# Re-ordered element-wise work, PSUM operands and a new order of seven products in a gated block

### What is the reference?

```python
x = x + tanh(g_xattn[0]) * attention(layernorm(x), ctx)   # 16 heads, 64 keys per batch
h = layernorm(x)                                          # x: (4, 512, 512)
gate = silu(qlinear(h, wq_gate, s_gate))                  # integer weights minus 128, 1408 columns
up   = qlinear(h, wq_up, s_up)
x = x + tanh(g_ffn[0]) * qlinear(gate * up, wq_down, s_down)
```

### What was edited?

The products of a block are made in the order P1 P2 P6 P5 P7 P3 P4, and their readers follow it. GpSimd adds its part of the second gate before it makes the second parts of the block before. P4's sum and the second Silu go to PSUM, and so do the scaled results of the down tiles. A row tile of a duo is normalised in four pieces, three of them of use to VectorE from PSUM or as a row for the split. VectorE takes over some of the weight sums from GpSimd, and GpSimd makes its own later. The softmax sums lie in a bank of scores, so that scores wait for the inverses. In the transition, each set of row sums stands one down tile later, and the down tiles use banks 0 and 1. A small Silu activation stands ahead of the feed-forward part.

```diff
--- before.py
+++ after.py
@@ -165,8 +165,6 @@
             n = OPERANDS.index(o)
             return xn_both[:, (n + 1) * HALF:(n + 2) * HALF] if n < 3 else x2_sums[:, (n - 3) * HALF:(n - 2) * HALF]
 
-        b12_row = xn_both[:, 0:HALF]
-
         def hi_rows(a, b):
             return x2_rows[:, a:b]
 
@@ -274,7 +272,7 @@
             return psum[:, (i % 2) * HL:(i % 2 + 1) * HL]
 
         warm_ps = psum[:, 2048:2560]
-        row_sum = psum[:, 2048:2048 + 2 * H].rearrange("p (m h) -> p m h", m=2)
+        row_sum = psum[:, 0:2 * HL].rearrange("p (m n) -> p m n", m=2)[:, :, 0:H]
 
         def out_ps(t):
             return psum[:, 3072 + (t % 2) * 512:3072 + (t % 2) * 512 + D]
@@ -285,18 +283,22 @@
         p1_ps, p2_ps, p6_ps, p5_ps, p7_ps, p3_ps, p4_ps = (bank(i) for i in range(7))
 
         def down_ps(i):
-            return bank(7 - i % 2)
+            return bank(i % 2)
 
         def last_ps(n):
 
-            return (bank(0), down_ps(DUO - 1))[n]
+            return (bank(2), down_ps(DUO - 1))[n]
+
+        silu2_ps = bank(7)
+        b12_ps = psum[:, 2048 + HALF:2048 + 2 * HALF]
+        below_ps = psum[:, 2560:2560 + 2 * HALF]
 
 
         worst = part_max[0:1, 0:4]
 
 
         names = ["g_up", "exp_scale", "v_up", "v_down", "tanh_x", "tanh_f",
-                 "attn_gain", "t0", "t1", "h_bound", "h_up", "gate_k", "up_k", "down_k"]
+                 "attn_gain", "t0", "t1", "h_bound", "h_up", "gate_k", "up_k", "down_k", "t_silu"]
 
         def s1(name):
             i = names.index(name)
@@ -449,7 +454,7 @@
             return x_res[:, bass.ds(t, 1), :].rearrange("p a n -> p (a n)")
 
         X1, X = 0, 1
-        S1_STEPS, S2_STEPS, S3_STEPS, S4_STEPS = 6, 5, 3, 7
+        S1_POOL, S2_POOL, S3_POOL, S4_STEPS = 4, 3, 3, 7
 
         def a11(a):
             return w_span(0, a)
@@ -716,17 +721,17 @@
                     pool.wait_ge(piece_cast, PPW + 4)
                     sum_of_weights(s1_parts[0:3], ALU.add)
                 elif t == 10:
-                    pool.wait_ge(piece_cast, 2 * PPW)
-                    sum_of_weights(s1_parts[3:], ALU.add)
-                    pool.wait_ge(weight_sums, S1_STEPS)
-                    sum_of_weights(s2_parts[0:1], ALU.subtract)
-                elif t == 11:
-                    sum_of_weights(s2_parts[1:3], ALU.subtract)
+                    pool.wait_ge(piece_cast, PPW + 5)
+                    sum_of_weights(s1_parts[3:4], ALU.add)
                 elif t == 12:
+                    pool.wait_ge(weight_sums, 4)
+                    pool.wait_ge(s1_rest, 2)
+                    sum_of_weights(s2_parts[2:3], ALU.subtract)
+                elif t == 13:
                     sum_of_weights(s2_parts[3:], ALU.subtract)
-                elif t == 13:
+                elif t == 14:
                     sum_of_weights(s3_parts[0:1], ALU.subtract)
-                elif t == 14:
+                elif t == 15:
                     sum_of_weights(s3_parts[1:], ALU.subtract)
 
             normalisation(X, 0, TPB)
@@ -744,6 +749,8 @@
             for t in range(1, NT):
                 if t == 1:
                     normalisation(X, TPB, TPB)
+                elif t == 11:
+                    normalisation(X1, 0, DUO)
                 if t + LAG < NT:
                     second_part_of_rows(t + LAG, (t + LAG) % 2)
                 probabilities(t, t % 2)
@@ -751,8 +758,6 @@
                     normalisation(X, 2 * TPB, TPB)
                 elif t == 8:
                     normalisation(X, 3 * TPB, TPB)
-                elif t == 11:
-                    normalisation(X1, 0, DUO)
                 elif t >= NT - TPB:
                     second_part_of_duo_rows(t - (NT - TPB))
                 weight_sums_of_period(t)
@@ -765,7 +770,8 @@
                 pool.wait_ge(attn_ready, NT)
                 pool.wait_ge(ffn_scales_ready, 1)
                 pool.wait_ge(piece_cast, PIECES)
-                pool.wait_ge(weight_sums, S1_STEPS + S2_STEPS + S3_STEPS)
+                pool.wait_ge(weight_sums, S1_POOL + S2_POOL + S3_POOL)
+                pool.wait_ge(s2_begun, 2)
                 pool.wait_ge(s4_step, S4_STEPS)
                 nc.gpsimd.memset(zeros, 0.0).then_inc(zeros_ready, 1)
                 for n in range(PIECES):
@@ -792,11 +798,11 @@
             def duo(p):
                 for j in range(JCH):
                     n = p * JCH + j
-                    if j:
-                        second_parts_of_hidden(n - 1)
                     pool.wait_ge(u2_ready, n + 1)
                     pool.wait_ge(p5_copied_again, n + 1)
                     nc.gpsimd.tensor_tensor(gate2_sb, gate2_sb, u2_sb, ALU.add).then_inc(gate2_begun, 1)
+                    if j:
+                        second_parts_of_hidden(n - 1)
                     pool.wait_ge(u3_ready, n + 1)
                     nc.gpsimd.tensor_tensor(hid_sb[1][n % 2], hid_sb[1][n % 2], u3_sb, ALU.add).then_inc(up2_ready, 1)
                     if p == 0 and 2 <= j < 4 + NEWTONS:
@@ -863,9 +869,9 @@
             nc.scalar.activation(s1("tanh_x"), gx[:, :], ACT.Tanh).then_inc(tanh_ready, 1)
             nc.scalar.activation(s1("tanh_f"), gf[:, :], ACT.Tanh).then_inc(tanh_ready, 1)
 
-            def normalise(dst, t):
-
-                return nc.scalar.activation(dst, x_tile(t), ACT.Identity, scale=ln_scale[:, bass.ds(t, 1)],
+            def normalise(dst, t, d0=0, d1=D):
+
+                return nc.scalar.activation(dst, x_tile(t)[:, d0:d1], ACT.Identity, scale=ln_scale[:, bass.ds(t, 1)],
                                             bias=ln_bias[:, bass.ds(t, 1)])
 
             def rows(n, t, m, fresh=False):
@@ -930,19 +936,27 @@
                 if n == 0:
                     act.wait_ge(x_lo_ready, NT)
                 else:
-                    act.wait_ge(x2_lo_ready, 2 * n)
+                    act.wait_ge(x2_lo_ready, 2 * n - 1)
                     act.wait_ge(t_ready, n)
-                for k in range(2):
-                    normalise(xn[k], p * DUO + (1 - k) * TPB + i).then_inc(x2_norm_ready, 1)
+                if n == TPB:
+                    act.wait_ge(u3_ready, JCH)
+                    act.wait_ge(gate2_ready, JCH)
+                above, below = p * DUO + TPB + i, p * DUO + i
+                normalise(b12_ps, above, 0, HALF).then_inc(x2_norm_ready, 1)
+                normalise(row_of("b22"), above, HALF, D).then_inc(x2_norm_ready, 1)
+                normalise(xn[1], below).then_inc(x2_norm_ready, 1)
+                normalise(below_ps, below).then_inc(x2_norm_ready, 1)
 
             def first_part_of_duo_rows(n):
                 if n:
                     act.wait_ge(x2_loaded[0], 16 * n)
-                act.wait_ge(x2_norm_ready, 2 * n + 2)
+                act.wait_ge(x2_norm_ready, 4 * n + 4)
                 nc.scalar.activation(hi_rows(0, OWN_W), xn_both[:, HALF:], ACT.Copy).then_inc(x2_hi_ready, 1)
 
             def first_part_of_duo_sums(n):
                 act.wait_ge(t_ready, n + 1)
+                if n:
+                    act.wait_ge(x2_lo_ready, 2 * n)
                 nc.scalar.activation(hi_rows(OWN_W, ROWS_W), x2_sums[:, :], ACT.Copy).then_inc(x2_hi_ready, 1)
 
             act.wait_ge(exp_scale_ready, 1)
@@ -960,6 +974,9 @@
                     first_part_of_duo_rows(i - (NT - TPB))
                     first_part_of_duo_sums(i - (NT - TPB))
 
+            act.wait_ge(tanh_ready, 2)
+            nc.scalar.activation(s1("t_silu"), s1("tanh_f"), ACT.Silu)
+
             def first_parts_of_hidden(n):
                 for d in range(2):
                     act.wait_ge(hidden_ready[d], n + 1)
@@ -970,6 +987,7 @@
                     n = p * JCH + j
                     act.wait_ge(p1_filled, n + 1)
                     if n:
+                        act.wait_ge(u2_ready, n)
                         act.wait_ge(gate1_ready, n)
                     nc.scalar.activation(p1_sb, p1_ps, ACT.Copy).then_inc(p1_copied, 1)
                     if j:
@@ -978,14 +996,18 @@
                     if n >= 2:
                         act.wait_ge(h_lo_ready[1], n - 1)
                     nc.scalar.activation(hid_sb[1][n % 2], p5_ps, ACT.Copy).then_inc(p5_copied, 1)
-                    act.wait_ge(p2_filled, n + 1)
+                    act.wait_ge(p5_refilled, n + 1)
                     nc.scalar.activation(gate2_sb, p5_ps, ACT.Copy).then_inc(p5_copied_again, 1)
                     if n == 0:
                         act.wait_ge(ffn_scales_ready, 1)
                     act.wait_ge(gate1_ready, n + 1)
                     nc.scalar.activation(gate1_sb, gate1_sb, ACT.Silu, scale=sg[:, j:j + 1]).then_inc(silu_ready[0], 1)
                     act.wait_ge(gate2_ready, n + 1)
-                    nc.scalar.activation(gate2_sb, gate2_sb, ACT.Silu, scale=sg[:, j:j + 1]).then_inc(silu_ready[1], 1)
+                    if n == 0:
+                        act.wait_ge(x1_ready, NT + 1)
+                    else:
+                        act.wait_ge(hidden_ready[1], n)
```

(86 more changed lines are left out.)

### What does the profiler show before the change?

The page is one execution under the profiler, slowest core; times in us unless marked ns, Lnnn a source line. Parts: engine busy times, 40 slices in busy tenths (PEclk is TensorE's granted clock), DMA queues, the critical chain, the costliest instruction groups (busy, mean ns, idle before and its releaser), DMA issues.

```text
span 497.3 us, 6337 instructions
## 1 busy us (share of the span) xinstructions
PE 464.8 (93%) x2202; PEld 224.6 (45%) x2202; DVE 329.8 (66%) x503; ACT 250.5 (50%) x330; POOL 261.8 (53%) x277
## 2 busy tenths in 40 slices
PE   8969999989999999999679999997879999997997
PEld 6614388434444444444224444443324444443444
DVE  1746898763898876759887776666362677775323
ACT  3566967525457544646341766665340566665000
POOL 0000004167767568889980689877432477777000
PEclk9989999999999999999979999999979999999999
DMA  8993023934569867656765000000775000000111
GB/s 282 420 367 163 0 87 105 285 76 86 105 171 188 180 165 163 148 127 129 139 107 95 1 0 2 0 1 2 153 153 139 21 1 0 1 1 0 47 60 65
DMA packets 89903, 52.64 MB, mean 106 GB/s; under 512 B 81553, under 2 KB 82065, under 8 KB 88465
## 3 DMA queue, kind: packets, MB, share of 16 engines
q1 hardware_dynamic: 89584, 52.10, 40.4%
q10 hardware_dynamic: 288, 0.16, 0.1%
HBM read 28.13 MB, written 4.19 MB: 65 GB/s over the span
## 4 chain that ended last, share of the span: by engine, by line
PE 30%; POOL 29%; ACT 12%; DVE 12%; issue 9%; DMA 5%; SPq 1%; DVEq 0%; ACTq 0%; POOLq 0%
PE psum L1593 11%; PE psum L1541 7%; POOL work L799 6%; POOL v_region L789 4%; PE psum L1526 4%; PE psum L1488 4%; DMA v_region<-in_wo 4%; POOL spare L684 3%; DVE work L1326 3%; POOL work L690 3%; DVE work L1323 3%; POOL g_region L789 2%; ACT g_region L824 2%; POOL x_rows L701 2%; ACT g_region L966 2%
## 5 line engine op out<-in xcount | busy, mean ns | idle before, releaser
L1561 PE MATMUL psum<-v_region,g_region 128*128 128x512 f16 x544 | 123.3, 379 | 0.7 <-issue 0.7
L1541 PE MATMUL psum<-v_region,work 128*128 (+1 forms) x384 | 88.7, 390 | 8.0 <-DVE x_res L1208 7.7
L1561 PEld LDWEIGHTS psum<-v_region,g_region 128*128 128x128 f16 x544 | 53.1, 98 | 65.2 <-issue 1.2
L1526 PE MATMUL psum<-g_region,work 128*128 (+1 forms) x360 | 80.0, 379 | 1.3 <-DMA work<-x_parts 1.3
L1541 PEld LDWEIGHTS psum<-v_region,work 128*128 128x128 f16 x384 | 38.3, 100 | 56.5 <-issue 13.9
L1593 PE MATMUL psum<-g_region,v_region 128*128 128x512 f16 (+1 forms) x246 | 59.3, 374 | 3.8 <-DVE spare L1356 3.8
L1526 PEld LDWEIGHTS psum<-g_region,work 128*128 128x128 f16 x360 | 35.1, 98 | 44.1 <-DMA work<-x_parts 1.8
L684 POOL TENSOR_TENSOR spare<-work,spare 128x1024 f16<-128x1024 f32 x16 | 34.5, 2159 | 18.7 <-ACT spare L898 18.7
L1593 PE MATMUL psum<-g_region 128*128 128x512 f16 x128 | 35.5, 379 | 7.6 <-POOL v_region L789 6.5
L799 POOL TENSOR_TENSOR work<-work 128x512 f32<-128x512 f32 x22 | 27.9, 1269 | 25.4 <-ACT work L982 25.4
L868 ACT ACTIVATE work<-x_res,ln_bias,ln_scale 128x512 f32<-128x512 f32 x32 | 24.9, 803 | 28.3 <-POOL x_rows L701 13.3
(11 more groups left out here) (145 smaller groups left out, 790.4 us busy)
## 6 DMA issues: line engine op xcount, KB each, us to landing
work<-in_wffn SPq DMA_DIRECT2D x15, 512.0 KB, 4.7
x_res<-in_wq SPq DMA_DIRECT2D x4, 1024.0 KB, 16.6
out<-spare SPq DMA_DIRECT2D x15, 256.0 KB, 2.0
g_region<-in_wkcq SPq DMA_DIRECT2D x4, 768.0 KB, 15.8
v_region<-in_wo SPq DMA_DIRECT2D x3, 1024.0 KB, 15.8
x_res<-in_x SPq DMA_DIRECT2D x3, 1024.0 KB, 5.2
g_region<-in_wqr SPq DMA_DIRECT2D x4, 384.0 KB, 14.4
g_region<-in_wkckv SPq DMA_DIRECT2D x1, 1024.0 KB, 6.3
```

The lines of the kernel that those rows point to most:

```text
L1526: last = nc.tensor.matmul(scores_ps(k)[:, n * 512:(n + 1) * 512], xt[:, m, sx, c, :], g_at(sy, c, b, n), start=c == 0 and sx + sy == 0, st ...
L1541: last = nc.tensor.matmul(out_ps(k), pt[:, m, sx, q, :], v_at(q, sy, b), start=q == 0 and sx + sy == 0, stop=q == PAIRS - 1 and sx == 1)
L1561: last = nc.tensor.matmul(ps, blocks(w, c), operand(o, sx, c), start=begin and c == 0 and (sx, w) == terms[0], stop=end and c == 1 and (sx ...
```

### What were the times without the change?

| what | value |
|---|---|
| median of 3 runs | 498.23 us (495.93 to 499.42) |
| profiled execution, its time / span | 499.28 us / 497.3 us |
| TensorE busy | 464.8 us (93%) |
| VectorE / ScalarE / GpSimd busy | 329.8 / 250.5 / 261.8 us |
| TensorE's mean granted clock | 0.982 |
| VectorE's add of a PSUM operand, 512 columns (L1348) | 688 ns, 22 times |
| GpSimd's gate add, 512 columns (L799) | 1269 ns, 22 times |
| ScalarE's normalisation, 512 columns (L868) | 803 ns |

### What happened to the run time?

The edit cost 2.3% of the run time.

The changed kernel takes 509.94 us as the median of 4 runs (508.07 to 511.84), against 498.83 us of the kernel before beside it: a ratio of 1.0232, interval 1.0172 to 1.0291. It is 11 us slower, where 481 us was forecast. The profiled execution has a span of 508.6 us and took 510.43 us.

What follows compares the result with a forecast made beforehand. It took TensorE to set the feed-forward part's end, held back by a 6.43 us element-wise loop per block. Terms 5 + 4 + 2 + 5 = 16 us off 498.2, and about a microsecond more, give 481 us, 473 to 491 in 8 of 10 cases.

Steps and rivals of the forecast that it cites:

- the loop is cut: Feed-forward blocks: GpSimd's gate add ahead of the second parts cuts the 6.43 us loop, leaving GpSimd about 4.9 us; gain 5 us.
- The strongest other side: Scores' wait for inverses binds, one microsecond or more in each of fourteen tiles, later operand transposes eating boundary gains; near 502 us.
- The chance of 0.03 for slower: Whole kernel: probability given to a result slower by over 1%, beside 0.91 for faster and 0.06 for within 1%.
- The transition between the duos: Between the duos: TensorE's 4.8 us wait for VectorE's scaling shrinks with sums one tile later and rows begun sooner; 4 us back.
- The clock's term of 2 us: Behind the wait between the duos: 2 of the 2.5 us that the 0.83 clock costs in 15 us come back.
- The attention's end: Attention's end: TensorE's 7.7 us wait for residuals, which stand behind VectorE sums, shrinks; 5 us back, clock included.

### Why was the prediction wrong: a new loop in place of the one that was cut?

**The main cause.** The kernel went from 498.8 to 509.9 us because GpSimd now makes the second parts of the block before between its gate add and its up add, where it made them ahead of both. With GpSimd's old order put back in the changed kernel, and nothing else, it took 491.24 us (ratio to the kernel before 0.9873); with the new order alone in the kernel before, 526.57 us (1.0574). So this order alone turns a gain of 6 us into a loss of 11.

**The step that failed: "the loop is cut".** The prediction found that a block's element-wise work came round every 6.43 us, against about 6.0 us of TensorE, by a chain over GpSimd's second parts, its gate add and VectorE's first hidden product. It argued that the gate add, once put ahead of the second parts, cuts this loop and leaves GpSimd only 4.9 us of work per block, for a gain of 5 us. The first loop was indeed cut. But it was the load of GpSimd that was added up, and not the dependences of each of its operations in the new order. The up add (1.24 us) now has both second parts (2.23 us) between the gate add and itself. The second hidden product needs it, ScalarE rounds that product before it copies P5 of the next block, and the next gate add needs those copies. In the changed kernel's trace this turn is 7.29 us: gate add 1.27, second parts 2.23, up add 1.24, VectorE's product 0.76, and some 1.8 us in ScalarE's three operations with hand-overs. TensorE started 56 matmuls in 15 us instead of 72, and the product phases (11 blocks each) grew from 66.5 us to 73.7 and 74.5 us. The forecast gain of 5 us came out as a loss of roughly 19 us: 15.3 us in the product phases and 3.7 us behind the second one, where TensorE waits 1.1 us longer for second parts and then runs at a granted clock of 0.88 for 15 us, with 1.00 before.

**That it is the up add's place, and not the gate add's,** was shown by moving it alone: with the order gate add, up add, second parts, the changed kernel took 482.77 us. The turn was 6.06 us, the wait for GpSimd at the duos' ends 2.3 us instead of 8.3 us (6.5 us in the kernel before), and both product phases 66.47 us. In this kernel the forecast gain of 5 us from a cut loop is there, as 4.2 us less waiting. Its time is near the 481 us forecast, but it isn't the kernel of the diff.

**The strongest other side was the wrong one.** The prediction saw the danger in scores that wait for a tile's inverses, ending near 502 us. That wait came to 1.6 us in two places; the transpose that this side also feared cost 3.2 us at the last probabilities. Neither made the kernel slower. The chance of 0.03 for slower left out that an engine's new order is a new dependence for everything placed later.

**The transition between the duos was sized fairly.** Forecast: 4 us from the scaling no longer standing behind row sums, and 2 us of clock. TensorE's 4.8 us wait there vanished, and the stretch from the first down tile to the next product went from 49.7 to 44.8 us, although the wait for second parts in it was 4.1 us instead of 3.5. The clock's term of 2 us hardly came in: the granted clock was 0.86 in the 15 us behind the wait, against 0.83 before, a mix of the levels 1.2 and 2.4 GHz. By the traces the new GpSimd order lost it: with the old order put back in the changed kernel the stretch took 42.2 us, and with the up add first 41.3 us, both at a granted clock of 1.00 throughout, so that all of the 6 us forecast was there.

**The attention's end was forecast about right, and waits ahead of it took a part back.** Up to the first product 2.8 of the 5 us came (267.0 instead of 269.8 us). The last block of scores began at 233.16 instead of 231.54 us, with the 1.6 us of waits for inverses ahead of it; from there to the first product TensorE took 33.8 us instead of 38.2, a gain of 4.4 us. The waits for residuals fell from 7.7 to 1.2 us, but the last transposes of probabilities became a wait of 3.2 us. The two kernels that differ from the changed one only in GpSimd's order run the same operations up to the first product and reached it at 265.1 and 263.5 us, so single traces spread by 3.5 us here. Part of the gain can be seen at one kind of operation: VectorE's row sums of 256 columns, one of them 2.05 us beside GpSimd with both operands in SBUF, took 0.41 to 0.42 us each with one operand in PSUM, also beside GpSimd's work. The Trainium skill, SBUF — State Buffer, section "SBUF: two separate sides", names the shared port pair that such an operation then leaves to GpSimd; the trace agrees. That these sums alone brought the residuals forward wasn't tested.

**The products' order is not the cause.** With it alone in the kernel before, the kernel took 500.19 us, 0.5% more than before (interval 0.2 to 0.8%), and TensorE had no wait for VectorE's adds inside the blocks. Whether those 0.5% are the order's stays open.

### What carries over to other kernels?

When an operation is moved ahead on an in-order engine, write out the chain of every operation that it passes and of every one that stays behind, until it closes on itself in the next turn. In this kernel the longest such turn set the pace, and not the engine's busy time: GpSimd was busy 9.46 of 15 us in the slow stretch, and the loop through it, 7.29 us a block, still held TensorE back. Then try the work that nobody in the loop waits for (here the second parts, which only the down tiles and a buffer two blocks later need) last in the engine's order: the order gate add, up add, second parts took 482.8 us, where second parts first took 491.2 us and the order of the diff 509.9 us.

### What did the runs show of the hardware?

A VectorE product of 512 columns with two SBUF operands took 1.35 us where it met GpSimd's work, and GpSimd's add behind it 1.71 us instead of 1.27; with one operand in PSUM the same pair took 0.75 and 1.26 us. The benefit of the PSUM operand was hidden in the kernel before, where the same product ran while GpSimd was idle, in 0.75 us. It became worth about half a microsecond per block once the new order put the two side by side.
